# Another order of the first normalisations, keys roped in two halves around the second tile's low part, and that tile's transposes behind the key projection

## The chip, the cores and the metric

The kernel is one program on the 8 cores of one Trainium2 chip. Every core works on 512 of the 4096 tokens and exchanges nothing with the others. The metric is the device time in microseconds of the slowest core.

## The reference

```python
def reference(...):
    x = x + layernorm(attention(layernorm(x)))      # 16 query heads, 4 key/value heads, head size 32
    x = x + layernorm(experts(layernorm(x)))        # 8 experts, the best 2 per token, and a shared one
    return x

# in attention, per 128 queries: keys of the window of 128 and of the first 16 tokens (meta)
q, k, v = x @ Wq + bq, x @ Wk + bk, x @ Wv + bv
q, k = rope(q), rope(k)                             # a*cos + swap_pairs(a)*sin
y = softmax(mask(q k' / sqrt(32))) v;   return y @ Wo + bo
```

x is 2 x 2048 x 512 in float32. All products that matter keep float32 accuracy.

## The kernel before, in words

Every product is made of three passes of a faster 32-bit format: a matrix is split into a high part (a copy, on ScalarE) and a low part (the difference, on VectorE or GpSimd), and TensorE adds high x high, high x low and low x high (L455, L458, L463, four matmuls each). Every engine has its own program, written out by hand; engines wait for each other by semaphores. So the order of the statements is the order of work.

What the change touches is the start, until the first scores. Row sets of x are numbered: 0 is the halo (the 128 tokens ahead of the core's own), 1 is the first own tile, 2 the 16 meta tokens (META_SET), 3 the second own tile, 4 and 5 the others. For each of the sets 0 to 3:

- VectorE takes mean and variance (`variance_in`: BN_STATS, BN_AGGR, and an addition that writes `ve_in`).
- GpSimd raises it to the power -1/2 (`rsqrt_in`, L1004).
- Sets 0 and 2 are then normalised by VectorE (`normalise_in`, L1177). For sets 1 and 3 VectorE writes only the shift (`shift_in_of`, L1172), and ScalarE normalises (L777).
- TensorE turns the rows (`x_transposes`, L437), ScalarE copies the high part out of the bank (`xT_high`, L760), VectorE the low part (`xT_low`, L1181).

Between the transposes TensorE runs two matmuls on zeros (`keep_busy`, L581), and 16 of them ahead of all. The first keys (`keys(0)`) need sets 0, 1 and 2; the first queries (`queries(0)`, `queries(1)`) need sets 1 and 3. Weights are split too: `w_high` on ScalarE, `w_low` on GpSimd (L1008), in the order key, four queries, value.

The first keys and half of the first queries are roped in their bank by VectorE (`rope_in_bank`: L1191, a shuffle, L1195, L1197); the other queries are roped by GpSimd (`rope_queries`, L1016 to L1020), with the swap by VectorE. The first scores (L511, `scores(0)`) wait for both. Behind them 16 chunks follow (4 tiles x 4 query groups), with scores, maxima, exponentials, transposes and, between them, the projections that are left. GpSimd also normalises sets 4 and 5 in chunk 2 (L1044).

`turns()` lists all uses of the TensorE banks in order. A semaphore counts the filled ones, so the list must stand as TensorE fills them.

Of the kernel before, what the change touches and what calls it, by code (L numbers as in the profile page):

```python
# [109 lines left out]
def turns():  # L110

    uses = [(("xT", 0), "t0"), (("xT", 1), "t1"), (("xT", 2), "t2"), (("xT", 3), "s2"), (("k", 0), "s0"),
            (("q_first", 0), "y"), (("q", 1), "t0")]
# [41 lines left out]
def build(nc, ins, out):  # L155
# [8 lines left out]
    with keep:  # L164
# [256 lines left out]
        def _(pe):  # L421
# [8 lines left out]
            def x_transposes(n):  # L430
                turn_rows(n, take("xT", n))

            def turn_rows(n, bank):
                pe.wait_ge(xn_ready[n], 1)
                rows = rows_of(n)
                for c in range(KC):
                    last = nc.tensor.transpose(bank[:, c * rows:(c + 1) * rows], xn_rows(n)[:, c * P:(c + 1) * P], ident[0:rows, 0:rows])  # L437
                last.then_inc(t_full, 1)

            def columns(cols):  # L440

                return lambda xT, c: xT[:, c, cols]
# [4 lines left out]

            def projection(use, m, moving, n, newest, turned=None):

# [7 lines left out]
                for c in range(KC):  # L457
                    nc.tensor.matmul(rows, w_lo[:, m, c, :], moving(xT_hi, c), start=False, stop=False)  # L458
                if use == ("k", 0):
                    turn_rows(3, turned)  # L460
                wait_emptied(pe, ("xT", newest))
# [4 lines left out]
            def keys(part):  # L466
                cols = K_COLS[part]
                if part == 2:
                    pe.wait_ge(meta_copied, 2)
                turned = None if part else take("xT", 3)  # L470
                projection(("k", part), K_PART, columns(cols), cols.stop - cols.start, K_SETS[part], turned)

# [113 lines left out]
            for n in range(3):  # L586
                x_transposes(n)
                keep_busy(2)
            keys(0)
            queries(0)  # L590
            queries(1)
# [166 lines left out]
        def _(act):  # L758
# [106 lines left out]

            normalise_in(1)
            xT_high(0)
            w_high(K_PART)
            xT_high(1)
# [123 lines left out]
        def _(pool):  # L993
# [76 lines left out]
            w_low(Q_PART + 2)  # L1070
            w_low(Q_PART + 3)
            rope_queries(1)

            for c in SLOTS:
                if c == 0:
                    w_low(V_PART)
                if c in (1, 2):
                    rope_queries(c + 1)
                if c == 2:
                    rope_second_queries()  # L1080
                    rsqrt_in(4)
                    normalise_in(4)
                    rsqrt_in(5)
                    normalise_in(5)
# [58 lines left out]
        def _(dve):  # L1143
# [38 lines left out]

            def rope_in_bank(use, m, out, cols, roped, at=0):

                wait_full(dve, use)
                x, table = psum_of(use)[:, at:at + out.shape[1]], cs[0][:, :, cols]
                for n in range(2):
# [4 lines left out]
                steps.wait()  # L1192
                steps.mark(nc.vector.stream_shuffle(x, x, SWAP))
                steps.wait()
                steps.mark(nc.vector.scalar_tensor_tensor(x, x, b_col[:, 1, m:m + 1], table[:, 1, :], ALU.add, ALU.mult))  # L1195
# [155 lines left out]
            variance_in(0)  # L1351
            variance_in(1)
            normalise_in(0)
            shift_in_of(1)
            variance_in(META_SET)
            normalise_in(META_SET)
            variance_in(3)
            xT_low(0)
            shift_in_of(3)
            xT_low(1)  # L1360
            xT_low(META_SET)
            xT_low(3)
            rope_in_bank(("k", 0), K_PART, kT[:, K_COLS[0]], K_COLS[0], k_roped[0])
            rope_first_queries()

# [215 lines left out]
```

## Time and profile before

| what | value |
|---|---|
| time, median of 3 runs | 152.5 us (151.82 to 152.56) |
| the profiled execution's own time | 151.92 us |
| its span on the slowest core (core 7) | 150.1 us |
| spans of the 8 cores | 149.0 to 150.1 us |
| TensorE busy | 137.9 us, 92% of the span |
| VectorE busy | 108.1 us, 72% |
| ScalarE busy | 90.2 us, 60% |
| GpSimd busy | 72.6 us, 48% |

The span runs from the first to the last instruction of a core. The device time of the same execution is 1.8 us longer, for what lies around the span. All starts below are in us from the start of the span. Matmuls overlap, so a busy TensorE is not one at its peak.

### The profile page before, as it was taken

What the parts mean: (1) busy time and instruction counts of PE and PEld (TensorE: products, weight loads), DVE (VectorE), ACT (ScalarE), POOL (GpSimd) and SP (SyncE); (2) the same over time, 40 slices, a digit from 0 to 9 for tenths busy, and PEclk for the clock granted to TensorE, in tenths of its full rate; (3) what the DMA queues carried; (4) which work ended last, traced back from release to release, by engine and by line L of the source; (5) the groups of instructions that cost most, each with busy time, mean ns of one, the idle gap of its engine ahead of it and who ended that gap; (6) DMA issues with size and microseconds to landing.
All of it is one profiled execution on the core that took longest, in us unless ns stands there. A gap on an engine that the chain in (4) does not pass through costs nothing.

```text
span 150.1 us, 3214 instructions; the slowest of 8 cores (149.0 to 150.1 us)
## 1 busy us (share of the span) xinstructions
PE 137.9 (92%) x1147; PEld 111.2 (74%) x1147; DVE 108.1 (72%) x332; ACT 90.2 (60%) x239; POOL 72.6 (48%) x82
## 2 busy tenths in 40 slices
PE   6987799996999989999998999999999999999960
PEld 4656688873787757877676679999988888887840
DVE  1675879985765585989899679628958354868783
ACT  3067468999793786878988372046776426473221
POOL 0255986999767553920194175320583032460221
PEclk9999999999999999999999999999999999999998
DMA  5899965600000000079800000130005100000034
GB/s 145 176 270 336 327 213 160 259 7 0 4 0 0 0 7 0 2 223 261 349 16 0 0 4 0 70 87 4 2 4 158 52 4 0 0 0 0 0 137 143
DMA packets 5487, 12.84 MB, mean 86 GB/s; under 512 B 1096, under 2 KB 2376, under 8 KB 5088
## 3 DMA queue, kind: packets, MB, share of 16 engines
q1 hardware_dynamic: 5328, 12.32, 26.8%
q0 software_dynamic: 144, 0.33, 0.8%
q8 instruction: 9, 0.15, 0.4%
q14 instruction: 6, 0.05, 0.1%
HBM read 11.58 MB, written 1.06 MB: 84 GB/s over the span
## 4 chain that ended last, share of the span: by engine, by line
PE 70%; DVE 8%; POOL 8%; ACT 6%; DMA 3%; issue 2%; DVEq 0%; SPq 0%; POOLq 0%
PE s_bank L656 12%; PE t_bank L684 11%; PE t_bank L656 6%; PE y_bank L549 5%; PE y_bank L684 4%; PE s_bank L511 4%; PE t_bank L520 4%; DMA x_all<-early 3%; POOL xn L1044 3%; PE t_bank L455 3%; PE t_bank L524 3%; PE t_bank L458 3%; PE t_bank L463 3%; PE y_bank L559 2%; DVE s_bank L1234 2%
## 5 line engine op out<-in xcount | busy, mean ns | idle before, releaser
L814 ACT ACTIVATE probs<-s_bank,neg_max 128x208 f32<-128x208 f32 x64 | 27.6, 450 | 8.8 <-DVE neg_max L1234 8.3
L1234 DVE CUSTOM_DVE_ANT_0 s_bank<-s_bank,mask_sb 128x208 f32<-128x208 f32 x64 | 22.4, 403 | 10.7 <-PE s_bank L511 10.6
L1122 POOL TENSOR_TENSOR wu_lo<-wu_raw,wu_hi 128x512 fp32r<-128x512 f32 x8 | 10.7, 1348 | 23.8 <-ACT wu_hi L760 15.4
L814 ACT ACTIVATION_READ_ACCUMULATOR probs<-s_bank,neg_max 128x1 f32 x64 | 14.1, 220 | 0.0
L656 PE MATMUL s_bank<-x2T_hi,wd_hi 128*128 128x256 f32 (+1 forms) x36 | 11.9, 331 | 0.0
L656 PE MATMUL s_bank<-x2T_lo,wd_hi 128*128 128x256 f32 (+1 forms) x36 | 11.5, 319 | 0.0
L656 PE MATMUL s_bank<-x2T_hi,wd_lo 128*128 128x256 f32 (+1 forms) x36 | 11.4, 318 | 0.0
L511 PE MATMUL s_bank<-kT,qT 32*64 32x208 f32 x256 | 10.5, 359 | 1.0 <-issue 0.8
L1225 DVE COPY pT_rest<-t_bank 80x512 f32<-80x512 f32 x16 | 10.8, 674 | 0.7 <-PE t_bank L524 0.7
L684 PE MATMUL t_bank<-wu_hi,h_hi 128*128 128x512 f32 x27 | 10.6, 394 | 0.2 <-DVE h_lo L1444 0.2
L1444 DVE TENSOR_TENSOR h_lo<-h_sb,h_hi 128x512 fp32r<-128x512 f32 x8 | 6.0, 756 | 6.7 <-ACT h_hi L760 6.6
L520 PEld LDWEIGHTS t_bank<-ident_sb,probs 128*128 128x128 f32 x64 | 6.7, 141 | 5.2 <-issue 5.2
L684 PE MATMUL t_bank<-wu_lo,h_hi 128*128 128x512 f32 x27 | 10.6, 391 | 0.0
L684 PE MATMUL t_bank<-wu_hi,h_lo 128*128 128x512 f32 x27 | 10.5, 391 | 0.0
L520 PE MATMUL t_bank<-ident_sb,probs 128*128 128x128 f32 x64 | 10.4, 285 | 0.0
L760 ACT ACTIVATE pT_main<-t_bank 128x512 f32<-128x512 f32 x16 | 9.7, 609 | 0.4 <-PE t_bank L520 0.4
L524 PE MATMUL t_bank<-ident_sb,probs 128*80 128x128 f32 x64 | 9.6, 273 | 0.0
L581 PE MATMUL s_bank<-warm 128*128 128x512 f32 x22 | 8.0, 510 | 1.5 <-DVE warm L1350 1.5
L1234 DVE DVE_READ_ACCUMULATOR2_ANT neg_max<- 128x1 f32 x64 | 9.1, 143 | 0.0
L1008 POOL TENSOR_TENSOR w_lo<-w_raw,w_hi 128x512 fp32r<-128x512 f32 x6 | 7.7, 1298 | 2.1 <-ACT w_hi L760 2.0
L999 POOL TENSOR_TENSOR rs_attn<-ve_attn,minus_half 128x1 f32<-128x1 f32 x4 | 2.2, 551 | 13.5 <-DVE ve_attn L1152 13.5
L1016 POOL TENSOR_TENSOR qT<-q_rows,cs_sb 128x256 f32<-128x256 f32 x7 | 5.2, 738 | 6.6 <-ACT q_rows L794 6.6
(220 smaller groups left out, 404.1 us busy)
## 6 DMA issues: line engine op xcount, KB each, us to landing
wu_raw<-wu SPq DMA_DIRECT2D x1, 2304.0 KB, 13.7
w_raw<-early SPq DMA_DIRECT2D x6, 256.0 KB, 6.6
wd_raw<-wd SPq DMA_DIRECT2D x1, 1536.0 KB, 7.7
wo_raw_sb<-early SPq DMA_DIRECT2D x1, 1024.0 KB, 10.5
x_all<-early SPq DMA_DIRECT2D x3, 256.0 KB, 4.6
wd_raw<-wd SPq DMA_DIRECT2D x1, 768.0 KB, 6.0
comb_wide<-comb_rows_dram SPq DMA_DIRECT2D x3, 256.0 KB, 4.0
out_rows<-x_all SPq DMA_DIRECT2D x3, 256.0 KB, 2.0
```

The lines of the kernel that those rows point to most:

```text
L511: last = nc.tensor.matmul(s_bank[g][h * HALF:(h + 1) * HALF, 0:WINDOW], qT[head, r, group, at:at + HALF], kT[head, WINDOW_AT[b]:WINDOW_AT[ ...
L520: last = nc.tensor.transpose(bank[:, g * P:(g + 1) * P], probs[:, c % 2, g, 0:P], ident[:, :])
L524: last = nc.tensor.transpose(bank[0:REST, g * P:(g + 1) * P], probs[:, c % 2, g, P:WINDOW], ident[:, :])
L581: nc.tensor.matmul(s_bank[3][:, :], warm[:, 0:P], warm[:, :], start=True, stop=True)
L656: last = nc.tensor.matmul(down_bank(e)[:, cols], w[:, e % DOWN_BUFS, c, :], x[:, c, cols], start=(i == 0), stop=(i == 3 * KC - 1))
L684: last = nc.tensor.matmul(u_bank[j][:, :], h[:, e % BUFS, tok], w[:, e % BUFS, :], start=(e == 0 and n == 0), stop=(e == UNITS - 1 and n = ...
L760: return nc.scalar.activation(out, in_, ACT.Copy)
L814: nc.scalar.activation(probs[:, c % 2, g, :], s_bank[g][:, 0:WINDOW], ACT.Exp, bias=neg_max[:, c % 2, g:g + 1], scale=-1.0, accum_out=row_ ...
L1008: nc.gpsimd.tensor_tensor(w_lo[:, m, :, :], w_raw[:, m, :, :], w_hi[:, m, :, :].bitcast(F32), ALU.subtract).then_inc(w_lo_ready[m], 1)
L1122: nc.gpsimd.tensor_tensor(wu_lo[:, e % BUFS, :], wu_raw[:, e, :], wu_hi[:, e % BUFS, :].bitcast(F32), ALU.subtract).then_inc(wu_lo_ready, 1)
L1225: nc.vector.tensor_copy(pT_rest[0:REST, c % REP, :], psum_of(use)[0:REST, :]).then_inc(emptied["pr"], 1)
L1234: nc.vector.tensor_tensor_reduce(out=s_bank[g][:, 0:WINDOW], in0=s_bank[g][:, 0:WINDOW], in1=mask_sb[:, c // REP, :], scale=-SCALE, scalar ...
```

## The change

No instruction is added or removed. Five things move:

1. VectorE: mean and variance of the meta rows come ahead of the shift of set 1, and that ahead of the normalisation of set 0. `xT_low(1)` comes ahead of the shift of set 3.
2. ScalarE: the high part of the key weights comes ahead of the high part of set 0.
3. TensorE: the transposes of set 3, which stood between the second and third pass of the keys, come behind the third.
4. VectorE: the rope of the first keys is cut in two; `xT_low(3)` stands between its second and third operation.
5. GpSimd: the low part of the fourth query weights moves behind the rope of queries 1, and that of the value weights behind the rope of queries 2.

```diff
 def turns():
-    uses = [(("xT", 0), "t0"), (("xT", 1), "t1"), (("xT", 2), "t2"), (("xT", 3), "s2"), (("k", 0), "s0"),
+    uses = [(("xT", 0), "t0"), (("xT", 1), "t1"), (("xT", 2), "t2"), (("k", 0), "s0"), (("xT", 3), "s2"),
@@ TensorE
                     nc.tensor.matmul(rows, w_lo[:, m, c, :], moving(xT_hi, c), start=False, stop=False)
-                if use == ("k", 0):
-                    turn_rows(3, turned)
                 wait_emptied(pe, ("xT", newest))
...
             keys(0)
+            x_transposes(3)
             queries(0)
@@ ScalarE
             normalise_in(1)
+            w_high(K_PART)
             xT_high(0)
-            w_high(K_PART)
             xT_high(1)
@@ GpSimd
             w_low(Q_PART + 2)
-            w_low(Q_PART + 3)
             rope_queries(1)
 
             for c in SLOTS:
                 if c == 0:
-                    w_low(V_PART)
+                    w_low(Q_PART + 3)
                 if c in (1, 2):
                     rope_queries(c + 1)
+                if c == 1:
+                    w_low(V_PART)
@@ VectorE
-            def rope_in_bank(use, m, out, cols, roped, at=0):
+            def rope_in_bank(use, m, out, cols, roped):
+                rope_begun(use, m, out, cols)
+                rope_ended(use, m, out, cols, roped)
+
+            def rope_begun(use, m, out, cols):
...
                 steps.wait()
                 steps.mark(nc.vector.stream_shuffle(x, x, SWAP))
+
+            def rope_ended(use, m, out, cols, roped):
+                x, table = psum_of(use)[:, 0:out.shape[1]], cs[0][:, :, cols]
                 steps.wait()
                 steps.mark(nc.vector.scalar_tensor_tensor(x, x, b_col[:, 1, m:m + 1], table[:, 1, :], ALU.add, ALU.mult))
@@ VectorE, in order of time
             variance_in(0)
             variance_in(1)
+            variance_in(META_SET)
+            shift_in_of(1)
             normalise_in(0)
-            shift_in_of(1)
-            variance_in(META_SET)
             normalise_in(META_SET)
             variance_in(3)
             xT_low(0)
+            xT_low(1)
             shift_in_of(3)
-            xT_low(1)
             xT_low(META_SET)
+            first_keys = ("k", 0), K_PART, kT[:, K_COLS[0]], K_COLS[0]
+            rope_begun(*first_keys)
             xT_low(3)
-            rope_in_bank(("k", 0), K_PART, kT[:, K_COLS[0]], K_COLS[0], k_roped[0])
+            rope_ended(*first_keys, k_roped[0])
             rope_first_queries()
```

VectorE before, from the variance of set 1 to the first low part (x_all holds sets 0 and 1 here, x_meta_sb the meta rows):

```order
L1152 TENSOR_SCALAR ve_in<-mv_in 128x1
L1177 TENSOR_SCALAR x_all<-x_all,mv_in,rs_in_sb 128x512
L1172 TENSOR_SCALAR shift_in<-mv_in,rs_in_sb 128x1
L1148 BN_STATS st_in<-x_meta_sb 16x6
L1150 BN_AGGR mv_in<-st_in 16x2
L1152 TENSOR_SCALAR ve_in<-mv_in 16x1
L1177 TENSOR_SCALAR x_meta_sb<-x_meta_sb,mv_in,rs_in_sb 16x512
L1148 BN_STATS st_in<-x_all 128x6
L1150 BN_AGGR mv_in<-st_in 128x2
L1152 TENSOR_SCALAR ve_in<-mv_in 128x1
L1181 TENSOR_TENSOR xT_lo<-t_bank,xT_hi 128x4x128
```

The same place in the changed kernel, whose line numbers are 3 lower here:

```order
L1149 TENSOR_SCALAR ve_in<-mv_in 128x1
L1145 BN_STATS st_in<-x_meta_sb 16x6
L1147 BN_AGGR mv_in<-st_in 16x2
L1149 TENSOR_SCALAR ve_in<-mv_in 16x1
L1169 TENSOR_SCALAR shift_in<-mv_in,rs_in_sb 128x1
L1174 TENSOR_SCALAR x_all<-x_all,mv_in,rs_in_sb 128x512
L1174 TENSOR_SCALAR x_meta_sb<-x_meta_sb,mv_in,rs_in_sb 16x512
L1145 BN_STATS st_in<-x_all 128x6
L1147 BN_AGGR mv_in<-st_in 128x2
L1149 TENSOR_SCALAR ve_in<-mv_in 128x1
L1178 TENSOR_TENSOR xT_lo<-t_bank,xT_hi 128x4x128 x2
```

The meta rows' three statistics now stand ahead of the shift and of the normalisation of x_all, and the shift stands first of those two. The two `xT_lo` of sets 0 and 1 now follow each other.

VectorE a little later, before: the low parts of sets 1, 2 and 3, the rope of the keys (s_bank, kT) and the first operation on the queries (y_bank):

```order
L1181 TENSOR_TENSOR xT_lo<-t_bank,xT_hi 128x4x128
L1181 TENSOR_TENSOR xT_lo<-t_bank,xT_hi 128x4x2x16
L1181 TENSOR_TENSOR xT_lo<-s_bank,xT_hi 128x4x128
L1191 SCALAR_TENSOR_TENSOR kT<-s_bank,b_col_sb,cs_sb 128x272
L1193 STREAM_SHUFFLE s_bank<-s_bank 128x272
L1195 SCALAR_TENSOR_TENSOR s_bank<-s_bank,b_col_sb,cs_sb 128x272
L1197 TENSOR_TENSOR kT<-s_bank,kT 128x272
L1191 SCALAR_TENSOR_TENSOR qT<-y_bank,b_col_sb,cs_sb 128x128
```

And in the changed kernel:

```order
L1178 TENSOR_TENSOR xT_lo<-t_bank,xT_hi 128x4x2x16
L1192 SCALAR_TENSOR_TENSOR kT<-s_bank,b_col_sb,cs_sb 128x272
L1194 STREAM_SHUFFLE s_bank<-s_bank 128x272
L1178 TENSOR_TENSOR xT_lo<-s_bank,xT_hi 128x4x128
L1199 SCALAR_TENSOR_TENSOR s_bank<-s_bank,b_col_sb,cs_sb 128x272
L1201 TENSOR_TENSOR kT<-s_bank,kT 128x272
L1192 SCALAR_TENSOR_TENSOR qT<-y_bank,b_col_sb,cs_sb 128x128
```

The low part out of s_bank (set 3) now stands behind the shuffle of the keys, not ahead of their rope.

GpSimd before, from the power for set 3 to the end of the rope of queries 2 (each rope is three operations):

```order
L1004 TENSOR_TENSOR rs_in_sb<-ve_in,minus_half 128x1
L1008 TENSOR_TENSOR w_lo<-w_raw,w_hi 128x512 x4
L1016 TENSOR_TENSOR qT<-q_rows,cs_sb 128x256
L1018 TENSOR_TENSOR q_swap<-q_swap,cs_sb 128x256
L1020 TENSOR_TENSOR qT<-qT,q_swap 128x256
L1008 TENSOR_TENSOR w_lo<-w_raw,w_hi 128x512
L1016 TENSOR_TENSOR qT<-q_rows,cs_sb 128x256
L1018 TENSOR_TENSOR q_swap<-q_swap,cs_sb 128x256
L1020 TENSOR_TENSOR qT<-qT,q_swap 128x256
```

And in the changed kernel, to the first operation of the next rope:

```order
L1000 TENSOR_TENSOR rs_in_sb<-ve_in,minus_half 128x1
L1004 TENSOR_TENSOR w_lo<-w_raw,w_hi 128x512 x3
L1012 TENSOR_TENSOR qT<-q_rows,cs_sb 128x256
L1014 TENSOR_TENSOR q_swap<-q_swap,cs_sb 128x256
L1016 TENSOR_TENSOR qT<-qT,q_swap 128x256
L1004 TENSOR_TENSOR w_lo<-w_raw,w_hi 128x512
L1012 TENSOR_TENSOR qT<-q_rows,cs_sb 128x256
L1014 TENSOR_TENSOR q_swap<-q_swap,cs_sb 128x256
L1016 TENSOR_TENSOR qT<-qT,q_swap 128x256
L1004 TENSOR_TENSOR w_lo<-w_raw,w_hi 128x512
L1012 TENSOR_TENSOR qT<-q_rows,cs_sb 128x256
```

One low part now stands behind the first rope of three operations, where the value weights' stood, and the last one behind the second.

## Rows read from the trace of the kernel before

**Rows 1.** cores: span and mean granted clock of two cores.

```profile
core 6: 149.0 us, clock 0.996
core 7: 150.1 us, clock 0.996
```

**Rows 2.** chain that ended last, core 7: start, length, what.

```profile
30.42 2.08 POOL xn L1044
```

**Rows 3.** timeline, core 7, 6.8 to 13.6: start, length, engine, line, operation.

```profile
6.83 0.54 DVE L1177 TENSOR_SCALAR x_all<-x_all,mv_in,rs_in_sb 128x512 f32<-128x512 f32 x1
...
6.99 0.79 POOL L1004 TENSOR_TENSOR rs_in_sb<-ve_in,minus_half 128x1 f32<-128x1 f32 x1 [1.12 <-DVE ve_in L1152]
...
7.51 0.63 PE L437 MATMUL t_bank<-ident_sb,x_all 128*128 128x128 f32 x4 [0.25 <-DVE x_all L1177]
7.81 0.21 DVE L1172 TENSOR_SCALAR shift_in<-mv_in,rs_in_sb 128x1 f32<-128x1 f32 x1 [0.44 <-POOL rs_in_sb L1004]
...
9.64 0.53 DVE L1177 TENSOR_SCALAR x_meta_sb<-x_meta_sb,mv_in,rs_in_sb 16x512 f32<-16x512 f32 x1 [0.65 <-POOL rs_in_sb L1004]
...
9.95 1.36 POOL L1008 TENSOR_TENSOR w_lo<-w_raw,w_hi 128x512 fp32r<-128x512 f32 x1 [0.35 <-ACT w_hi L760]
...
11.10 0.68 DVE L1181 TENSOR_TENSOR xT_lo<-t_bank,xT_hi 128x512 fp32r<-128x512 f32 x1
11.14 0.67 PE L455 MATMUL s_bank<-xT_hi,w_hi 128*128 128x272 f32 x4
11.28 0.54 POOL L1004 TENSOR_TENSOR rs_in_sb<-ve_in,minus_half 128x1 f32<-128x1 f32 x1
...
11.64 0.66 PE L458 MATMUL s_bank<-xT_hi,w_lo 128*128 128x272 f32 x4
...
11.86 0.21 DVE L1172 TENSOR_SCALAR shift_in<-mv_in,rs_in_sb 128x1 f32<-128x1 f32 x1
...
12.97 0.66 PE L437 MATMUL s_bank<-ident_sb,xn 128*128 128x128 f32 x4 [0.67 <-ACT xn L777]
...
13.52 5.12 POOL L1008 TENSOR_TENSOR w_lo<-w_raw,w_hi 128x512 fp32r<-128x512 f32 x4 [1.69 <-ACT w_hi L760]
```

**Rows 4.** timeline of core 7, 14 to 19 us, same columns.

```profile
14.32 0.74 PE L455 MATMUL y_bank<-xT_hi,w_hi 128*128 128x256 f32 x4 [0.18 <-ACT xT_hi L760]
...
14.90 0.49 DVE L1191 SCALAR_TENSOR_TENSOR kT<-s_bank,b_col_sb,cs_sb 128x272 f32<-128x272 f32 x1
...
15.45 0.63 PE L463 MATMUL y_bank<-xT_lo,w_hi 128*128 128x256 f32 x4
...
16.82 0.34 DVE L1191 SCALAR_TENSOR_TENSOR qT<-y_bank,b_col_sb,cs_sb 128x128 f32<-128x128 f32 x1
...
18.32 0.61 PE L511 MATMUL s_bank<-kT,qT 32*64 32x208 f32 x16 [0.84 <-issue]
```

**Rows 5.** timeline of core 6, first scores.

```profile
17.06 0.61 PE L511 MATMUL s_bank<-kT,qT 32*64 32x208 f32 x16 [0.85 <-issue]
```

**Rows 6.** timeline of core 7, DMA queue of SyncE.

```profile
2.12 0.43 SPq L361 DMA_DIRECT2D x_meta_sb<-early  x1
```

**Rows 7.** DMA issues: queue, count, KB each, median us to landing.

```profile
x_meta_sb<-early SPq DMA_DIRECT2D x1, 32.0 KB, 4.3
```

**Rows 8.** timeline of core 1, TensorE alone, 7 to 19 us.

```profile
7.93 0.60 PE L437 MATMUL t_bank<-ident_sb,x_all 128*128 128x128 f32 x4
...
10.72 0.67 PE L455 MATMUL s_bank<-xT_hi,w_hi 128*128 128x272 f32 x4
...
18.05 0.61 PE L511 MATMUL s_bank<-kT,qT 32*64 32x208 f32 x16 [0.84 <-issue]
```

**Rows 9.** timeline of core 7, GpSimd at 26 us.

```profile
26.16 0.74 POOL L1016 TENSOR_TENSOR qT<-q_rows,cs_sb 128x256 f32<-128x256 f32 x1 [1.27 <-ACT q_rows L794]
```

**Rows 10.** timeline of core 7 at 89 us.

```profile
88.89 1.29 POOL L1059 TENSOR_TENSOR wd_lo<-wd_raw,wd_hi 128x512 fp32r<-128x512 f32 x1
...
89.04 1.43 DVE L1161 TENSOR_SCALAR xn<-x_all,mv_x,rs_x 128x512 f32<-128x512 f32 x1 [0.86 <-POOL rs_x L999]
```

More of the change, by code:

```diff
@@ L430, in x_transposes @@
             def x_transposes(n):
-                turn_rows(n, take("xT", n))
-            def turn_rows(n, bank):
+                bank = take("xT", n)
                 pe.wait_ge(xn_ready[n], 1)
@@ L446, in own_columns, with projection @@
                 return lambda xT, c: tile_pairs(xT, Q_AT[group])[:, c, :, 0:P]
-            def projection(use, m, moving, n, newest, turned=None):
+            def projection(use, m, moving, n, newest):
                 bank = take(*use)
@@ L469, in keys @@
                     pe.wait_ge(meta_copied, 2)
-                turned = None if part else take("xT", 3)
-                projection(("k", part), K_PART, columns(cols), cols.stop - cols.start, K_SETS[part], turned)
+                projection(("k", part), K_PART, columns(cols), cols.stop - cols.start, K_SETS[part])
             def value_rows(group):
@@ L1181, in xT_low @@
                 nc.vector.tensor_tensor(xT_place(xT_lo, n), xT_in_bank(n), xT_place(xT_hi, n).bitcast(F32), ALU.subtract).then_inc(emptied["xT"], 1)
-            def rope_in_bank(use, m, out, cols, roped, at=0):
+            def rope_in_bank(use, m, out, cols, roped):
+                rope_begun(use, m, out, cols)
+                rope_ended(use, m, out, cols, roped)
+            def rope_begun(use, m, out, cols):
                 wait_full(dve, use)
-                x, table = psum_of(use)[:, at:at + out.shape[1]], cs[0][:, :, cols]
+                x, table = psum_of(use)[:, 0:out.shape[1]], cs[0][:, :, cols]
                 for n in range(2):
@@ L1193, in rope_in_bank @@
                 steps.mark(nc.vector.stream_shuffle(x, x, SWAP))
+            def rope_ended(use, m, out, cols, roped):
+                x, table = psum_of(use)[:, 0:out.shape[1]], cs[0][:, :, cols]
                 steps.wait()
```

## The prediction

> **What bounds the kernel now.** I read the cores first. Their spans differ by 1.1 us, and core 7 is the slowest [rows 1]. Then I read the chain of waits of core 7. From 35 us on it is nearly all TensorE, which is busy 92% of the span. From 26 to 35 us it runs through GpSimd, which ropes queries and then normalises sets 4 and 5 [rows 2]. Before that it is a chain over all engines, which the timeline of the first 19 us shows piece by piece [rows 3, 4].
>
> In that timeline I look for who is late. TensorE's first transposes start at 7.51, the keys' first pass at 11.14 and second pass at 11.64. Then TensorE stands until the normalised set 3 is there (12.97), because the transposes of set 3 stand ahead of the keys' third pass [rows 3]. The first queries start at 14.32. Their bank is full at 15.45 + 0.63 = 16.08, but VectorE is busy with the keys, whose rope it began only at 14.90, and comes to the queries at 16.82. The scores start at 18.32, after 0.84 of waiting [rows 4]. So 0.74 us are lost on VectorE between 16.08 and 16.82, behind the keys.
>
> Does an earlier start of the scores reach the end? The cores answer this. Core 6 starts its scores at 17.06, which is 1.26 ahead of core 7 [rows 4, 5], and its span is 1.1 shorter [rows 1]. So nearly all of a shift passes through.
>
> **The change on core 7, step by step.** All starts are in us.
>
> Statistics. The meta rows' statistics take the place of the normalisation of set 0, at 6.83 [rows 3]. Their transfer was issued at 2.12 and took 4.3 [rows 6, 7], so it lands at 6.4, in time. Before, 1.83 lay between the shift of set 1 (7.81) and the meta rows' normalisation (9.64), of which 0.54 is the power and about 0.3 the handing over to GpSimd and back (an estimate). The rest, 1.0, is the statistics. So the shift of set 1 comes at 6.83 + 1.0 = 7.8, as before. ScalarE's part of set 1 doesn't move. The normalisation of set 0 follows the shift, whose length of 0.21 overlaps it in part: by 0.13, an estimate, at 7.94. That is 1.11 later than 6.83, so the first transposes go from 7.51 to 8.62.
>
> Transposes to keys. How long TensorE needs from there when nothing holds it up is seen on core 1, where the transposes start late (7.93) and the keys at 10.72: 2.79 [rows 8]. So on core 7 the keys start at 8.62 + 2.79 = 11.41, 0.27 later than before. The meta rows' normalisation must not be later than that allows. Its power on GpSimd runs at the same time as the normalisation of set 0. Such a pair exists before: a power begun at 6.99 beside a normalisation begun at 6.83 took 0.79, where one alone took 0.54, and ended 0.41 behind it [rows 3]. So the meta rows' power ends at 7.94 + 0.54 + 0.41 = 8.89 and their normalisation starts at 8.92 instead of 9.64: early enough.
>
> Set 3. Its statistics move up with that by 0.72, and so does the first low part, from 11.10 to 10.38. Two low parts of 0.6 each (a start-to-start time, from a length of 0.68 that overlaps the next) now stand ahead of its shift: 10.38 + 1.2 = 11.6, where it was 11.86 [rows 3]. The power it needs stands behind the low part of the key weights on GpSimd (9.95), and ScalarE's copy for that moves one place up. If that gains nothing, the shift stays at 11.86 at the latest, and if it gains a whole copy, VectorE is the bound. I take 11.6. The normalised set 3 then exists 1.1 later, at 12.7.
>
> Keys, then transposes. Three passes of the keys at 0.50 apart (11.64 - 11.14) end at 11.41 + 1.5 = 12.91. The transposes of set 3 follow at 12.92 instead of 12.97. So TensorE is now held by its own work, and this part gains 0.05 only. The queries follow by 14.32 - 12.97 = 1.35, at 14.27, and their bank is full 1.76 behind that, at 16.03.
>
> Rope. The keys' bank is full at about 12.41 + 0.75 = 13.2. The first half of their rope, about half of 16.82 - 14.90 = 1.92, ends at 14.2, just as the high part of set 3 is there. The low part and the second half then end at 14.25 + 0.6 + 0.96 = 15.8. So VectorE waits for the queries' bank and ropes them at 16.07 instead of 16.82. The scores come 1.50 later (18.32 - 16.82) [rows 4], at 17.57. TensorE's second queries end 14.27 + 3.16 = 17.43, no hindrance. Gain: 18.32 - 17.57 = 0.75.
>
> GpSimd. The four low parts took 5.12 [rows 3], so one is 1.28. In front of the rope that starts at 26.16, GpSimd stood idle for 1.27, waiting for ScalarE [rows 9]. The value weights' low part now fills just this hole. Cost: 0 to 0.1; I take 0. If the hole were gone, it would cost 1.28, as this stretch is on the chain [rows 2]. The fourth query weights' part fills the place that the value weights' had, at nothing. The transfer of the first down weights waits for all low parts and goes out some 3 us later; it is wanted only in chunk 13, so nothing waits.
>
> Sum for core 7: -0.75. Other cores differ. On core 1 the first transposes are held by the 16 warming matmuls (7.93), and the later normalisation doesn't move them. By the same steps its scores start at 7.93 + 2.79 + 1.5 + 1.35 + 1.76 + 1.54 = 16.87, where they did at 18.05 [rows 8]: -1.18. A core like 6, which was early, gains the least, about 0.4. So what was slowest gains 0.75 to 1.2. Against the profiled execution's own 151.92 that makes 151.2 (span 149.35). That execution is at the low end of the three runs, whose median is 152.5. From the median I forecast 152.5 - 0.8 = 151.7.
>
> **A rule against a row.** A power beside a normalisation ended 0.41 behind it [rows 3]; the reverse also stands in the trace. At 88.89 GpSimd began a subtraction, and a normalisation of VectorE that began 0.15 later took 1.43 instead of 0.54 [rows 10]. It ended 0.29 behind GpSimd's end. So whoever is first makes the other wait. The Trainium skill states it as well (page "SBUF — State Buffer", section "Who interferes with whom"): GpSimd and a VectorE instruction in a two-port mode share one pair of ports, and the one that issues first has it for its whole instruction. By that rule, the trace agrees.
>
> **Rivals.**
>
> 1. GpSimd is first. In the changed kernel the normalisation of set 0 would start at 7.94 and the meta rows' power at about 7.96, too close to tell. Where VectorE won it was 0.16 ahead, where it lost 0.15 behind. If the power wins it ends at 8.50 and the normalisation at 8.50 + 0.29 = 8.79 instead of 8.48. The first transposes are 0.3 later on core 7, not on core 1. Gain on core 7: 0.45. Time 152.05.
>
> 2. Given back on GpSimd. If the 1.27 hole shrinks by as much as the start moves (the rope that opens it bound to GpSimd, the one that closes it bound to ScalarE), the value weights' part pushes the third rope by up to 0.75. For it: the hole fits by only a hundredth. Against it: both sides of it follow the scores, on core 6 as on core 7. Time 152.2 to 152.5.
>
> 3. Slower: the meta rows land late. The shift of set 1 and the normalisation of set 0 now stand behind their statistics. They land at 6.4 on core 7, 0.4 ahead of need [rows 6, 7]. Each us beyond 6.83 delays everything by one. Beyond 7.6 the gain is gone, and beyond 8.35 the kernel is slower by 0.5%. At 2.4 us late it is 152.5 - 0.8 + 2.0 = 153.7. Against it: only three transfers stand ahead of theirs.
>
> 4. Nothing arrives: another wait that I don't see takes the 0.75 before 35 us. Time 152.5.
>
> **How the numbers follow.** A measurement of this kernel tells about 0.5%, or 0.76 us, from no change. The forecast has a chance of 0.60. It lies between 0.75 and 1.2 of gain with scatter around it, so 0.48 of it is beyond 0.76 and 0.12 within. Rival 1 has 0.16 (0.02 faster, 0.14 same), rival 2 has 0.10 (same), rival 3 has 0.08 (slower), rival 4 has 0.06 (0.04 same, 0.02 slower). Sums: faster 0.50, same 0.40, slower 0.10. The range goes from the gain of 1.2 with a low run (151.92 - 1.2 = 150.7, I take 150.8) to rival 2's upper end, 152.5. Below it lie about 0.07, above it about 0.12.
>
> **What the profile will show.** Set 0 normalised at 7.9 and no longer at 6.8; the meta rows' normalisation near 8.9. The keys' three passes without a gap, and the transposes of set 3 right behind. VectorE's low part of set 3 between shuffle and second half of the keys' rope, and then a short wait for the queries' bank. Scores at 17.6, the third GpSimd rope at 25.4 with no idle time ahead of it. Wrong would make me: a wait for the meta rows' or the key weights' transfer, a longer power, a lower granted clock behind the longer gap (1.3 us) ahead of the first transposes, or an idle GpSimd at 30 us.

## The result, and the profile after

The changed kernel takes 151.61 us (median of 18 runs, 150.91 to 152.45) where the kernel before, run beside it, takes 152.17 (18 runs, 151.70 to 153.22). The ratio is 0.9957, with a 95% interval of 0.9938 to 0.9976: a gain of 0.56 us, beyond its own uncertainty but just under the 0.5% that the prediction called its resolution. The forecast was 151.7.

In the profiled execution, whose own time is 151.50 us, the slowest core is core 0 and no longer core 7 [rows 1]. Cores of the changed kernel (span, mean granted clock):

```profile
core 0: 149.7 us, clock 0.990
...
core 7: 149.4 us, clock 0.993
```

Its timeline, to be held against [rows 3, 4] (start, length, engine, line, operation, and in brackets the idle time ahead and what ended it):

```profile
6.64 0.68 DVE L1145 BATCH_NORM_STATS2 st_in<-x_meta_sb 16x6 f32<-16x512 f32 x1 [0.83 <-DMA x_meta_sb<-early]
...
7.63 0.19 DVE L1169 TENSOR_SCALAR shift_in<-mv_in,rs_in_sb 128x1 f32<-128x1 f32 x1
7.75 0.53 DVE L1174 TENSOR_SCALAR x_all<-x_all,mv_in,rs_in_sb 128x512 f32<-128x512 f32 x1
7.78 0.90 POOL L1000 TENSOR_TENSOR rs_in_sb<-ve_in,minus_half 16x1 f32<-16x1 f32 x1 [1.34 <-DVE ve_in L1149]
...
8.42 0.63 PE L435 MATMUL t_bank<-ident_sb,x_all 128*128 128x128 f32 x4 [0.65 <-DVE x_all L1174]
...
8.71 0.53 DVE L1174 TENSOR_SCALAR x_meta_sb<-x_meta_sb,mv_in,rs_in_sb 16x512 f32<-16x512 f32 x1 [0.44 <-POOL rs_in_sb L1000]
...
9.27 1.28 POOL L1004 TENSOR_TENSOR w_lo<-w_raw,w_hi 128x512 fp32r<-128x512 f32 x1 [0.59 <-ACT w_hi L756]
...
11.28 0.67 PE L453 MATMUL s_bank<-xT_hi,w_hi 128*128 128x272 f32 x4
11.37 0.21 DVE L1169 TENSOR_SCALAR shift_in<-mv_in,rs_in_sb 128x1 f32<-128x1 f32 x1
...
12.28 0.67 PE L459 MATMUL s_bank<-xT_lo,w_hi 128*128 128x272 f32 x4
...
12.79 0.60 PE L435 MATMUL s_bank<-ident_sb,xn 128*128 128x128 f32 x4
12.99 0.50 DVE L1192 SCALAR_TENSOR_TENSOR kT<-s_bank,b_col_sb,cs_sb 128x272 f32<-128x272 f32 x1 [1.22 <-PE s_bank L459]
...
14.06 0.69 DVE L1178 TENSOR_TENSOR xT_lo<-s_bank,xT_hi 128x512 fp32r<-128x512 f32 x1
...
14.08 0.74 PE L453 MATMUL y_bank<-xT_hi,w_hi 128*128 128x256 f32 x4 [0.69 <-ACT xT_hi L756]
...
14.66 0.50 DVE L1199 SCALAR_TENSOR_TENSOR s_bank<-s_bank,b_col_sb,cs_sb 128x272 f32<-128x272 f32 x1
...
15.12 0.63 PE L459 MATMUL y_bank<-xT_lo,w_hi 128*128 128x256 f32 x4
...
15.79 0.35 DVE L1192 SCALAR_TENSOR_TENSOR qT<-y_bank,b_col_sb,cs_sb 128x128 f32<-128x128 f32 x1 [0.15 <-PE y_bank L459]
...
17.30 0.61 PE L506 MATMUL s_bank<-kT,qT 32*64 32x208 f32 x16
```

The places to look at: set 0 is normalised at 7.75, between shift and power as forecast. TensorE goes through transposes, three key passes (11.28 to 12.28) and the transposes of set 3 (12.79) without a gap. The keys' rope begins at 12.99, lets the low part of set 3 in at 14.06, resumes at 14.66, and the queries' rope at 15.79 has waited 0.15 for its bank: VectorE is no longer late. In the kernel before it was late by 0.74 [rows 4].

GpSimd's third rope, which had 1.27 of idle time ahead of it [rows 9], has none now; a low part fills the place:

```profile
23.81 1.27 POOL L1004 TENSOR_TENSOR w_lo<-w_raw,w_hi 128x512 fp32r<-128x512 f32 x1
...
25.12 0.74 POOL L1012 TENSOR_TENSOR qT<-q_rows,cs_sb 128x256 f32<-128x256 f32 x1
```

It starts 7.82 behind the scores (17.30), as before: 26.16 - 18.32 = 7.84 [rows 4, 9]. The meta rows' transfer [rows 7] now stands on the chain that ended last:

```profile
2.12 4.50 DMA x_meta_sb<-early
6.64 0.69 DVE st_in L1145
```

Over the eight cores the scores start at 16.42 to 17.39 (mean 16.89), where they started at 17.06 to 18.32 (mean 17.75). So the mean core gained 0.86, and the span should have followed, because from the scores to the end every core of the kernel before took 131.72 to 131.94. In the changed kernel five cores take 131.73 to 131.91, but cores 0, 1 and 7 take 132.40, 132.47 and 132.60. The extra 0.6 begins in chunk 13, between the second and the third of four transposes, with no event that released TensorE (timeline of core 0):

```profile
73.71 0.44 PE L515 MATMUL t_bank<-ident_sb,probs 128*128 128x128 f32 x2
...
74.41 0.38 PE L515 MATMUL t_bank<-ident_sb,probs 128*128 128x128 f32 x2 [0.26 <-issue]
```

Behind them these three cores are about 0.6 late to the end. What this gap is stands at the end of the experiments.

### The profile page after: what moved, and what is told of

The parts are those of the page before. It is cut to its first block, busy times and chain, and to the rows that moved or that the text cites. A ratio compares the mean times of both kernels' runs of the same rounds, so it can differ in the third digit from the quotient of the medians.

```text
span 149.7 us, 3214 instructions; the slowest of 8 cores (148.3 to 149.7 us)
## 1 busy us (share of the span) xinstructions
PE 138.0 (92%) x1147; PEld 111.6 (75%) x1147; DVE 108.4 (72%) x332; ACT 90.4 (60%) x239; POOL 71.6 (48%) x82
## 3 DMA queue, kind: packets, MB, share of 16 engines
HBM read 11.58 MB, written 1.06 MB: 84 GB/s over the span
## 4 chain that ended last, share of the span: by engine, by line
PE 73%; DVE 9%; POOL 8%; DMA 3%; ACT 3%; issue 2%; SPq 1%; DVEq 0%; POOLq 0%
PE s_bank L652 12%; PE t_bank L680 11%; PE t_bank L652 6%; PE y_bank L544 5%; PE y_bank L680 4%; PE s_bank L506 4%; PE t_bank L515 4%; DMA x_meta_sb<-early 3%; POOL xn L1040 3%; PE t_bank L453 3%; PE t_bank L519 3%; PE t_bank L459 3%; PE t_bank L456 3%; PE y_bank L554 2%; PE y_bank L563 2%
## 5 line engine op out<-in xcount | busy, mean ns | idle before, releaser
L515 PEld LDWEIGHTS t_bank<-ident_sb,probs 128*128 128x128 f32 x64 | 6.7, 141 | 5.6 <-issue 5.6
L515 PE MATMUL t_bank<-ident_sb,probs 128*128 128x128 f32 x64 | 10.5, 285 | 0.3 <-issue 0.3
L576 PE MATMUL s_bank<-warm 128*128 128x512 f32 x22 | 8.5, 537 | 1.5 <-DVE warm L1354 1.5
L1050 POOL TENSOR_TENSOR yT_lo<-yT,yT_hi 128x512 fp32r<-128x512 f32 x4 | 5.6, 1402 | 5.6 <-ACT yT_hi L756 5.6
```

The lines of the kernel that those rows point to most:

```text
L515: last = nc.tensor.transpose(bank[:, g * P:(g + 1) * P], probs[:, c % 2, g, 0:P], ident[:, :])
L576: nc.tensor.matmul(s_bank[3][:, :], warm[:, 0:P], warm[:, :], start=True, stop=True)
```

## The experiments

"T0" is the start of the first transposes, "T3" that of set 3's. The table gives starts as means over the eight cores of each profiled execution, and the number of cores with the gap of chunk 13 (their first router logits come over 64.3 us behind the scores, the others' at 64.0 to 64.1).

| kernel | T0 | keys | T3 | scores | gap on cores |
|---|---|---|---|---|---|
| kernel before | 7.49 | 10.50 | 12.40 | 17.75 | 0 |
| changed kernel | 8.02 | 10.87 | 12.37 | 16.89 | 3 |
| rope in one piece | 7.94 | 10.78 | 12.41 | 17.72 | 4 |
| rope alone | 7.24 | 10.48 | 12.90 | 17.43 | 4 |
| statistics undone | 7.34 | 11.11 | 13.30 | 17.92 | 2 |
| high part late | 7.74 | 10.58 | 12.53 | 17.17 | 1 |
| GpSimd undone | 7.92 | 10.77 | 12.33 | 16.86 | 1 |
| meta rows earlier | 7.91 | 10.77 | 12.28 | 16.83 | 0 |
| meta rows last | 10.14 | 13.91 | 15.43 | 19.95 | 2 |
| before, meta rows last | 7.56 | 12.80 | 14.61 | 20.12 | 2 |
| one filler | 7.85 | 10.09 | 11.92 | 16.55 | 2 |
| before, one filler | 7.33 | 10.34 | 12.41 | 17.75 | 1 |
| meta earlier, one filler | 7.91 | 10.14 | 11.94 | 16.58 | 1 |
| meta earlier, no filler | 7.92 | 9.96 | 12.02 | 16.65 | 1 |

T0 itself differs from one execution to the next with the landing of the loads, so stretches between two starts say more than the starts. The first two lines already say where the gain lies. T3 did not move (12.40, 12.37). From T3 to the scores 5.35 became 4.52. In "rope alone" that stretch is 4.53 too, but T3 is 0.5 later. That kernel has two edits, the split rope and the transposes of set 3 behind the third key pass. The two together win 0.83 behind T3 and lose 0.5 ahead of it, and the other edits buy the 0.5 back. No run adds only one of the two to the kernel before, so which of them costs the 0.5 is read from the order of work alone: the transposes now wait for the third pass.

**The rope in one piece again.**

```diff
-            rope_begun(*first_keys)
             xT_low(3)
+            rope_begun(*first_keys)
             rope_ended(*first_keys, k_roped[0])
```

> The changed kernel with one part undone: the first keys are roped whole, behind the low part of set 3. My theory: most of the gain at the first scores is that VectorE does half of the keys' rope while it would wait for set 3. With it undone, the queries' rope waits for the keys' again: from the first transposes to the scores 9.6 us instead of 8.9, so 0.7 us later than in the changed kernel, ratio to the kernel before 0.998 to 1.001. Rival: the gain is that of the earlier statistics and the later transposes, then the start moves by less than 0.2 and the ratio stays at 0.995 to 0.997.

Measured: ratio 1.0002 (0.9975 to 1.0029), the theory's value. From T0 to the scores it took 9.65 on core 0, where the changed kernel takes 8.88. The keys' rope no longer starts while the low part of set 3 is awaited (timeline of core 1):

```profile
12.23 0.60 PE L435 MATMUL s_bank<-ident_sb,xn 128*128 128x128 f32 x4
...
14.11 0.49 DVE L1192 SCALAR_TENSOR_TENSOR kT<-s_bank,b_col_sb,cs_sb 128x272 f32<-128x272 f32 x1
...
16.02 0.34 DVE L1192 SCALAR_TENSOR_TENSOR qT<-y_bank,b_col_sb,cs_sb 128x128 f32<-128x128 f32 x1
...
17.52 0.61 PE L506 MATMUL s_bank<-kT,qT 32*64 32x208 f32 x16 [0.88 <-issue]
```

The keys' rope starts at 14.11, 1.88 behind the transposes of set 3; in the changed kernel it starts 0.20 behind them (12.79 and 12.99). Without the split rope no gain is left that these runs could tell from nothing, which is some 0.25%.

**The rope alone.** If the split is the whole gain, it should bring it alone, with the transposes of set 3 where the change puts them.

```diff
# added to the kernel before; everything else of the change left out
             keys(0)
+            x_transposes(3)
             queries(0)
...
+            rope_begun(*first_keys)
             xT_low(3)
-            rope_in_bank(("k", 0), K_PART, kT[:, K_COLS[0]], K_COLS[0], k_roped[0])
+            rope_ended(*first_keys, k_roped[0])
```

> The kernel before with one part of the change alone: the first keys' rope in two halves around the second tile's low part, and the fourth set's transposes behind all three key passes. The statistics, the normalisations, GpSimd's low parts, the high split of the key weights and the place of the fourth set's shift are those of before. Theory (the rope split is the whole gain, the other parts pay each other off): from the fourth set's transposes to the first scores 4.5 us, where the changed kernel has 4.51 and the kernel before 5.2 to 5.35; scores begin 0.5 to 0.75 us sooner than before, ratio to before 0.9955 (0.994 to 0.997), the same as the whole change. Rival (the early statistics, the early high split and the rope are worth something only together): the fourth set's transposes start later than before, since they now stand behind the third key pass, and the scores gain 0.3 us or less, ratio 0.998 to 1.0.

Measured: 0.9989 (0.9963 to 1.0014), the rival's value. Core 3:

```profile
11.37 0.66 PE L456 MATMUL s_bank<-xT_hi,w_lo 128*128 128x272 f32 x4
11.58 0.21 DVE L1168 TENSOR_SCALAR shift_in<-mv_in,rs_in_sb 128x1 f32<-128x1 f32 x1
11.71 0.88 DVE L1177 TENSOR_TENSOR xT_lo<-t_bank,xT_hi 128x512 fp32r<-128x512 f32 x2
...
12.64 0.78 PE L459 MATMUL s_bank<-xT_lo,w_hi 128*128 128x272 f32 x4 [0.61 <-DVE xT_lo L1177]
...
13.26 0.60 PE L435 MATMUL s_bank<-ident_sb,xn 128*128 128x128 f32 x4
```

From T3 to the scores (17.77) it took 4.51, as in the changed kernel. But the third key pass waits 0.61 for low parts that stand behind the shift of set 3 (11.58), and the transposes of set 3 stand behind that pass: 13.26, 2.39 behind the first key pass (10.87), where the changed kernel has 1.51 and the kernel before 1.83. Most of what the split wins is lost there: the mean core's scores are 0.32 earlier, not 0.86, and four cores have the gap of chunk 13. The split with the moved transposes, and the rest of the change, are each worth 0.1% or nothing by themselves and 0.4% together.

**The statistics in their old order.**

```diff
-            variance_in(META_SET)
-            shift_in_of(1)
             normalise_in(0)
+            shift_in_of(1)
+            variance_in(META_SET)
```

> The changed kernel with VectorE's order of before for the first statistics (normalise set 0, shift of set 1, statistics of the meta rows). Theory: the key weights' low part, now early on GpSimd, is then first at the ports that the meta rows' normalisation needs, which takes 1.3 us longer and delays all behind it on VectorE: transposes of set 3 about 1 us later than in the changed kernel, ratio 0.999 to 1.004. Rival: the order of the statistics only makes the first transposes 0.3 to 1.1 us late; undone, the scores come 0.2 to 0.3 earlier, ratio 0.993 to 0.995.

Measured: 1.0043 (1.0023 to 1.0064), slower than the kernel before and the theory's value. Core 4 and core 5:

```profile
9.10 1.26 POOL L1004 TENSOR_TENSOR w_lo<-w_raw,w_hi 128x512 fp32r<-128x512 f32 x1
9.16 1.48 DVE L1174 TENSOR_SCALAR x_meta_sb<-x_meta_sb,mv_in,rs_in_sb 16x512 f32<-16x512 f32 x1 [0.65 <-POOL rs_in_sb L1000]
...
10.69 0.42 PE L435 MATMUL t_bank<-ident_sb,x_meta_sb 16*128 16x16 f32 x4 [1.13 <-DVE x_meta_sb L1174]
...
13.86 0.66 PE L435 MATMUL s_bank<-ident_sb,xn 128*128 128x128 f32 x4
```

```profile
8.07 0.54 DVE L1174 TENSOR_SCALAR x_meta_sb<-x_meta_sb,mv_in,rs_in_sb 16x512 f32<-16x512 f32 x1 [0.65 <-POOL rs_in_sb L1000]
...
8.51 1.29 POOL L1004 TENSOR_TENSOR w_lo<-w_raw,w_hi 128x512 fp32r<-128x512 f32 x1 [0.47 <-ACT w_hi L756]
...
11.97 0.60 PE L435 MATMUL s_bank<-ident_sb,xn 128*128 128x128 f32 x4
```

The keys' high part now comes early, so on core 4 their low part reaches GpSimd 0.06 before the meta rows' normalisation reaches VectorE, and the normalisation takes 1.48 in place of 0.53. On six of the eight cores it was so, with leads of 0.00 to 0.06. On core 5 the normalisation came first and lost nothing; T3 is there at 11.97, on core 4 at 13.86. That is [rows 10] again. By the rule of the Trainium skill (page "SBUF — State Buffer", section "Who interferes with whom") that order of issue alone decides who blocks, the trace agrees: 0.06 us of lead cost 0.95.

**The keys' high part late again.**

```diff
-            w_high(K_PART)
             xT_high(0)
+            w_high(K_PART)
```

> The changed kernel with ScalarE's order of before (high part of set 0 ahead of that of the key weights). Theory: the key weights' low part ends 1 us later on GpSimd, the power for set 3 stands behind it, its shift comes 0.8 later, its transposes 0.45 later; ratio about 0.9987. Rival, and what the prediction said with 'if that gains nothing': TensorE's own work hides it, 0.05 later at most, ratio as the changed kernel's 0.9957.

Measured: 0.9981 (0.9955 to 1.0008), near the theory's value, with an interval that still overlaps that of the changed kernel. Core 0:

```profile
8.72 0.62 ACT L756 ACTIVATE w_hi<-w_raw 128x512 fp32r<-128x512 f32 x1
...
9.42 1.28 POOL L1004 TENSOR_TENSOR w_lo<-w_raw,w_hi 128x512 fp32r<-128x512 f32 x1 [1.60 <-ACT w_hi L756]
...
10.42 0.67 PE L453 MATMUL s_bank<-xT_hi,w_hi 128*128 128x272 f32 x4
...
10.66 0.55 POOL L1000 TENSOR_TENSOR rs_in_sb<-ve_in,minus_half 128x1 f32<-128x1 f32 x1
...
11.25 0.21 DVE L1169 TENSOR_SCALAR shift_in<-mv_in,rs_in_sb 128x1 f32<-128x1 f32 x1 [0.65 <-POOL rs_in_sb L1000]
...
12.36 0.66 PE L435 MATMUL s_bank<-ident_sb,xn 128*128 128x128 f32 x4
```

The low part goes to GpSimd at 9.42, 1.86 behind T0 (7.56) in place of 0.85, and the power for set 3 waits behind it (10.66). The shift comes 3.69 behind T0, where the changed kernel has 11.37 - 8.42 = 2.95, and T3 comes 1.94 behind the keys in place of 1.51: 0.43 lost.

**GpSimd in its old order.**

```diff
             w_low(Q_PART + 2)
+            w_low(Q_PART + 3)
             rope_queries(1)
...
                 if c == 0:
-                    w_low(Q_PART + 3)
+                    w_low(V_PART)
```

> The changed kernel with GpSimd's order of before (four query weights' low parts ahead of the first rope, the value weights' behind it). Theory: the prediction put nothing on this part, but with earlier scores the first rope of GpSimd would start about 0.6 us behind its queries, the second rope 0.45 behind its own, and the scores of chunk 2 wait for it; so 0.45 us slower than the changed kernel, ratio about 0.9985, with the scores of chunk 0 unmoved. Rival: the holes on GpSimd hide it, ratio as the changed kernel's, 0.9957.

Measured: 0.9955 (0.9936 to 0.9975), the rival's value; the theory of 0.45 us missed. The first rope starts 1.04 behind the scores in place of 0.52, the second 4.50 in place of 4.15, the third 7.82, as in every kernel here. The moved low parts are worth nothing; the idle time ahead of the third rope absorbs either order.

**The meta rows asked for earlier, and last.** In the first of these the meta rows' load stands ahead of the identity's, in the second and third (of the changed kernel and of the kernel before) behind that of set 1.

```diff
# earlier
+            load("x_meta", x_meta[:, :], ld_meta)
             load("ident", ident[:, :], ld_eye)
-            load("x_meta", x_meta[:, :], ld_meta)
# last
             load("ident", ident[:, :], ld_eye)
-            load("x_meta", x_meta[:, :], ld_meta)
             load("w_k", w_raw[:, K_PART, :, :], ld_w[K_PART])
             load("x1", x_all[:, 2, :], ld_x1)
+            load("x_meta", x_meta[:, :], ld_meta)
```

> The changed kernel, with the meta rows' load one place earlier in SyncE's queue, ahead of the identity's. Theory: on about half of the cores the meta rows' statistics, now second on VectorE's path, wait for that transfer (0.1 to 0.9 us in the changed kernel's profile, 0.9 on its slowest core). Issued 0.46 earlier, the wait goes on nearly all cores: first scores 0.2 earlier on average, ratio to the kernel before 0.993 to 0.9955. Rival: the landing doesn't follow the issue, or the slowest core is set by the first tile's landing: ratio as the changed kernel's 0.9957.

> The changed kernel, with the meta rows' load issued three places later, behind the key weights and the second own tile (1.4 us later, behind 512 KB). Theory (the prediction's rival 3): the shift of set 1 and the normalisation of set 0 stand behind the meta rows' statistics, so the first scores move one for one with the landing. It lands at 8 to 8.7 instead of about 6; scores about 2 us later, ratio 1.007 to 1.012. Rival: hidden behind the warming matmuls, ratio below 1.000.

> The kernel before with the same late load of the meta rows. Theory: its meta rows' statistics are wanted only at 7 to 8 us and hold up neither set 0 nor set 1, so it loses half of what the changed kernel loses: 0.7 to 1.2 us, ratio 1.004 to 1.008. Rival: as much as the changed kernel, as the keys need the meta rows in both: ratio 1.012.

Measured: 0.9944 (0.9922 to 0.9967), 1.0205 (1.0171 to 1.0238) and 1.0150 (1.0117 to 1.0184). Earlier, the wait is gone on nearly all cores, but the mean core's scores are only 0.06 earlier where 0.2 was expected; the slowest is then the one whose first tile lands last, and the time hardly moves. The two late ones cost more than either theory, and more than either rival. Last, both kernels lose. The changed one loses 2.5% on itself, 1.0 point more than the other, and not by the wait alone. In the changed kernel, from T0 to the keys cores 3, 6 and 7 took the usual 2.86, the other five 4.21 to 4.43. Stretches of two us of core 0 and core 3 (TensorE busy, its loads, VectorE, ScalarE, GpSimd, then the granted clock as a share of full speed, DMA share, GB/s):

```profile
9.00:11.00 2.00, 0.46 (x3) 0.49 (x4) 1.49 (x6) 1.03 (x2) 0.90 (x1) 0.82 0.98 311
11.00:13.00 2.00, 2.00 (x10) 1.70 (x9) 1.92 (x5) 0.91 (x2) 1.61 (x2) 0.50 1.01 312
13.00:15.00 2.00, 2.00 (x12) 1.35 (x11) 1.00 (x3) 1.03 (x3) 0.18 (x1) 0.83 1.06 349
```

```profile
11.00:13.00 2.00, 2.00 (x14) 1.47 (x14) 1.93 (x6) 1.47 (x4) 1.69 (x2) 1.00 1.00 327
```

The granted clock fell to 0.50, that is from 2.4 to 1.2 GHz, and the transposes of set 0 took 1.08 in place of 0.63. Ahead of it TensorE had stood idle for 2.64 on core 0. But core 3 stood for 3.30 and kept 1.00, so the length of the gap alone does not tell. That TensorE's clock is gated by how busy it has been is also what the Trainium skill says (page "TensorE: Matmul & The Clock Gate", section "What's actually happening"); the trace agrees on the five cores and shows nothing of it on the other three. The kernel before lost clock as well: its meta rows' transposes waited 2.18, 3.09 and 2.21 on cores 0, 3 and 6, and behind that these cores had 0.50. So how the 1.0 point of difference divides into wait and clock is not shown. In the changed kernel with its loads in place the gap is 0.65 on core 0, and the clock stays at 1.00.

**One filler in place of two** behind each of the first three transposes (a filler is a matmul on data that nobody uses).

```diff
             for n in range(3):
                 x_transposes(n)
-                keep_busy(2)
+                keep_busy(1)
```

> The changed kernel with one warming matmul instead of two between the first transposes. Theory: from the first transposes to the keys TensorE is held by its own work (2.8 us), so three matmuls less of 0.21 bring the keys 0.6 earlier, but the transposes of set 3 then wait for ScalarE and come only 0.3 earlier: ratio 0.993 to 0.9945. Rival: the keys wait for VectorE or the high parts all the same, ratio 0.9957; or TensorE's granted clock or pace falls in the longer holes, ratio over 1.

Measured: 0.9910 (0.9887 to 0.9932), 150.88 us, better than the 0.993 to 0.9945 of the theory. Core 0:

```profile
8.00 0.63 PE L435 MATMUL t_bank<-ident_sb,x_all 128*128 128x128 f32 x4 [0.25 <-DVE x_all L1174]
...
10.24 0.76 PE L453 MATMUL s_bank<-xT_hi,w_hi 128*128 128x272 f32 x4
...
10.84 0.67 PE L456 MATMUL s_bank<-xT_hi,w_lo 128*128 128x272 f32 x4
...
11.06 0.28 DVE L1178 TENSOR_TENSOR xT_lo<-t_bank,xT_hi 128x128 fp32r<-128x128 f32 x1
...
11.40 0.77 PE L459 MATMUL s_bank<-xT_lo,w_hi 128*128 128x272 f32 x4
...
12.05 0.66 PE L435 MATMUL s_bank<-ident_sb,xn 128*128 128x128 f32 x4
```

The keys start 2.24 behind T0 in place of 2.86. Then the passes stand 0.60 and 0.56 apart in place of 0.50; the third waits for the meta rows' low part (11.06 + 0.28), the rest of the stretch I can't assign. Of the 0.62 on the keys 0.17 arrives from T0 to the scores (8.70 in place of 8.87, means). Against the changed kernel's median that is less than the 0.73 measured: the mean T0 was also 0.17 earlier in the profiled execution, and the rest stays unexplained. The two kernels did not run side by side, so the starts bear out some 0.2 us for the filler, the times up to 0.7.

> The kernel before with one filler matmul in place of two behind each of the first three transposes, nothing else. Theory (in the kernel before the fourth set's transposes wait for the shift, the fourth normalisation and not for TensorE, and the keys' rope waits behind the low part): the keys start 0.3 to 0.6 us sooner, but the scores by 0.2 us at most, ratio 0.9985 to 1.0; the filler is worth more in the changed kernel (0.0047 there). Rival (the filler is paid alike in both): scores 0.5 us sooner, ratio 0.995 to 0.997.

Measured: 0.9991 (0.9973 to 1.0009), the ratio of the theory. The same edit on the kernel before is worth nothing that shows, not even the earlier keys that the theory had: from T0 to the keys it takes 3.01 as before, and T3 and scores are not earlier (12.41 and 17.75). TensorE's fillers came onto the path only through the change.

> The changed kernel with one filler matmul in place of two behind each of the first three transposes, and the meta rows asked for ahead of the identity. The first edit alone measured 0.991, the second alone 0.9944, against 0.9957 of the changed kernel. Theory (the two are independent: one shortens first transposes to scores by 0.2, the other takes the wait of the meta statistics for its transfer away, 0.9 us on the core that was slowest): scores between 16.2 and 16.9 us on all cores, ratio 0.9895 (0.988 to 0.991). Rival (the slowest core is then the one whose first tile lands last, whatever the meta rows do): 0.991, no better than less filler alone.

> As the run with one filler, but with none between the first transposes. Theory (with one filler the key passes already start 0.6, 0.56 and 0.65 us apart, that is they wait for high and low parts, so TensorE is no longer what they wait for): the scores begin at most 0.15 us sooner than with one filler, ratio the same to 0.001. Rival 1 (the filler still stands on the path): 0.2 to 0.3 us sooner, ratio 0.002 lower. Rival 2 (the idle time lets the granted clock fall to half, as on core 0 of the run with the meta rows last): passes 1.0 us or more apart on some cores, ratio above 0.995.

Measured: 0.9922 (0.9896 to 0.9948) at 150.98 us, and 0.9939 (0.9906 to 0.9972) at 150.87. The first misses its theory of 0.9895: the meta rows' load adds nothing to the filler's gain. Against the kernel with the earlier load (0.9944) the filler is here worth 0.2%, and the scores are 0.25 earlier. Without fillers eight of twelve executions took 150.71 to 151.03. In the other four, cores took 150.2 to 151.4 at a mean granted clock of 0.968 to 0.981, and the times were 151.99 to 153.15. So rival 2 of that run came about in part: the fillers pay for a steady clock. With one filler each none of the twelve executions of the two kernels had a core below 0.989. The best ratio is that of the changed kernel with one filler, 0.9910; the interval of the kernel with the earlier load and one filler overlaps it.

**The gap of chunk 13.** The kept traces tell more of it than that it comes and goes. It stands on 24 of 112 cores, and its place follows the program. In the kernels with two fillers it stands ahead of the third of the four transposes at L515. With one filler, that is with three matmuls less ahead of it, it stands three matmuls later, and with none, six matmuls later (core 0 of "one filler", core 4 of "meta earlier, no filler"):

```profile
74.09 0.49 PE L519 MATMUL t_bank<-ident_sb,probs 128*80 128x128 f32 x3 [0.21 <-issue]
```

```profile
74.71 1.16 PE L554 MATMUL y_bank<-wo_hi,yT_hi 128*128 128x512 f32 x4 [0.52 <-issue]
```

So it is a place in TensorE's list of instructions. Ahead of it each trace has a transfer of 16 KB on a queue that the profile calls instruction. On 80 of the 88 cores without the gap it had landed by 55.45 us behind the start of the scores. On 18 of the 24 cores with the gap it landed at 55.9 or later, and no core without the gap has it so late; in between stand 6 cores with the gap and 8 without. On all 24 TensorE went on 1.2 to 1.7 us behind the landing. The longest gap, 1.66 on core 7 of "rope in one piece", goes with one of the latest landings (57.05). So what TensorE waits for there is, by all 112 cores, the next piece of its program. That is read from the traces, not from a run that moved it, and what makes the piece late is open.

## Why the prediction was right, and where it was not

The mechanism was right: TensorE's chain and VectorE's rope meet the queries' bank in time, and most of the shift of the scores reaches the end. The number was helped by luck. Forecast was a gain of 0.8 us (152.5 to 151.7), measured 0.56, with 0.37 to 0.94 by the interval. That the time came out within 0.1 of 151.7 is partly because the kernel before took 152.17 beside it and not 152.5. And the prediction gave 0.50 to a gain of over 0.5% and 0.40 to none beyond that; 0.43% is the less likely of the two. Step by step:

- **Statistics.** From their start to the normalisation of set 0 1.11 was forecast, and 7.75 - 6.64 = 1.11 measured. The meta normalisation came 0.96 behind that of set 0; 8.92 - 7.94 = 0.98 was forecast.
- **The port.** VectorE won on all cores, with the power taking 0.90 (8.89 - 7.96 = 0.93 forecast). Rival 1 did not occur, though the lead was only 0.02 to 0.03; it was so on all eight cores.
- **Keys.** From T0 to keys 2.86 (2.79), three passes 0.50 apart, T3 1.51 behind, queries 1.29 behind that (1.35), their bank 1.67 (1.76), scores at T0 + 8.88 (8.95). These terms are each within 0.1.
- **The high part of the keys: mis-sized.** I wrote that if it gained nothing, the shift of set 3 would stay "at 11.86 at the latest", so that it mattered little. It measured 0.43 on T3 and 0.24% of the time, the latter within the noise of the two. What the step had wrong is what that copy waits for. In its old place it stands behind the high part of set 0, which waits for T0, and the change itself makes T0 later. In "high part late" the shift came 3.69 behind T0. With the forecast's T0 of 8.62 that is 12.31, not 11.86.
- **The meta rows' transfer: need mis-sized.** On core 0 it landed at 2.12 + 4.50 = 6.62, not far from the 6.4. But I took 6.83 as the time of need from core 7, where the second tile had come late. On core 0 VectorE began the statistics of set 1 at 4.72, and where nothing is waited for the meta rows' begin 1.0 behind those; they could have begun at 5.7 and began at 6.64. By the same working the waits are 0.9, 0.4, 0.3 and 0.1 us on cores 0, 1, 4 and 2, and none on the others. This is rival 3 at a small dose, at most 0.2 us on the mean core. It does not make core 0 the slowest: the scores start last on core 6 (17.39), which has no such wait.
- **First transposes.** I took core 7, where they had waited for the normalisation, as the rule. On the other seven T0 stood 1.0 to 2.4 behind the normalisation before, with the warming matmuls right ahead of it (core 1: [rows 8]), so about half of the 1.1 of delay hid there: the mean T0 came 0.53 later. The mean core gained 0.86 where core 7's sum gave 0.75. Core 7 itself gained 1.52 (16.80 in place of 18.32), but its second tile, which VectorE had awaited for 0.64 before, was not awaited in this execution; that part is not the change's.
- **Pass-through: not whole.** I counted all of the shift as arriving. The gap in chunk 13 took 0.6 from three cores, one of them the slowest. Without it core 6 would have been the slowest, at 149.3, and the profiled span would have fallen by 0.8; it fell by 0.4, to 149.7. This is rival 4, a wait that the prediction did not see, though a small one and behind 35 us. That it also makes the 0.56 of the medians out of 0.8 is likely and not shown, as 0.8 lies within the interval.
- **GpSimd.** Costs nothing, as forecast. Rival 2 did not occur.

What stays open is why that piece of the program lands late, and whether the change makes it more frequent. The gap stood on 3 of 24 cores in the kernels with the whole old order and on 21 of 88 in the others, which chance can give too.

## What to carry to other kernels

Find the two chains that meet (here TensorE to the queries' bank, and VectorE's rope) and price an edit only by the one that is late; shortening the one brings nothing until the other is shortened as well, so test the parts both alone and left out. When a chain has been shortened, look again at what was free before: filler matmuls that cost nothing in the kernel before cost 0.2 to 0.5% in the changed one. Before a shift is counted as arriving, look at every core for a wait behind it. And take landing times from every core, not from the slowest core of one execution.

## What the runs showed of the hardware that was not expected

- A lead of 0.06 us on GpSimd stretched a 0.53 us VectorE normalisation to 1.48.
- Gaps of 2.0 to 3.5 us ahead of T0 were followed by half the granted clock on five of eight cores in the same execution and left it on three, with the longest of the spared gaps 3.30.
- TensorE stood for 0.2 to 1.7 us at one place of its program with no releaser, on 24 of 112 cores, and went on 1.2 to 1.7 us behind the landing of a 16 KB transfer of the instruction queue.
